# A decoder block on eight cores: experts summed on TensorE, maxima split by the upper halves of floats, another order

**Profile.** The page is one execution under the profiler, slowest core; times in us unless marked ns, Lnnn a source line. Parts: engine busy times, 40 slices in busy tenths (PEclk is TensorE's granted clock), DMA queues, the critical chain, the costliest instruction groups (busy, mean ns, idle before and its releaser), DMA issues.

```text
span 170.2 us, 4060 instructions; the slowest of 8 cores (167.8 to 170.2 us)
## 1 busy us (share of the span) xinstructions
PE 136.6 (80%) x1450; PEld 89.7 (53%) x1450; DVE 112.0 (66%) x354; ACT 73.8 (43%) x163; POOL 70.3 (41%) x195
## 2 busy tenths in 40 slices
PE   0178995496999998998999888699998798758981
PEld 0054443261676754567865344577763356527661
DVE  6656896739887669885554885987524595452641
ACT  3036724332657555247754121396651227505220
POOL 7781960302358773038443101437401597411311
PEclk9999999759999999999999975999999999999997
DMA  5999535200000800000000000000000000000000
GB/s 121 80 285 323 196 122 119 76 0 0 4 2 4 183 8 0 0 4 0 4 0 4 0 2 0 2 4 0 6 0 0 4 0 0 4 0 0 2 19 15
DMA packets 3940, 6.77 MB, mean 40 GB/s; under 512 B 1032, under 2 KB 2960, under 8 KB 3728
## 3 DMA queue, kind: packets, MB, share of 16 engines
q1 hardware_dynamic: 3488, 6.04, 12.7%
q10 hardware_dynamic: 432, 0.46, 2.2%
HBM read 5.59 MB, written 0.92 MB: 38 GB/s over the span
## 4 chain that ended last, share of the span: by engine, by line
PE 59%; DVE 20%; issue 9%; ACT 4%; POOL 3%; DMA 2%; POOLq 0%; DVEq 0%; ACTq 0%
PE ps L632 8%; PE ps L595 7%; PE ps L514 7%; PE ps L571 6%; PE ps L563 3%; PE ps L543 3%; DMA X<-x_dram 2%; PE ps L763 2%; DVE stats L979 2%; DVE hn L991 2%; DVE junk L1036 2%; POOL roots L321 2%; PE ps L467 2%; PE ps L605 2%; DVE acc L1133 2%
## 5 line engine op out<-in xcount | busy, mean ns | idle before, releaser
L880 ACT ACTIVATE probs<-ps 128x512 f32<-128x512 f32 (+1 forms) x64 | 34.4, 570 | 15.6 <-PE ps L571 15.0
L514 PE MATMUL ps<-K,Q 128*128 128x512 bf16 (+2 forms) x80 | 24.6, 349 | 3.5 <-DVE mx L1036 1.6
L321 POOL TENSOR_TENSOR roots<-mv,power 128x1 f32<-128x1 f32 x14 | 7.9, 563 | 45.2 <-DVE mv L981 44.2
L1036 DVE CUSTOM_DVE_ANT_0 junk<-ps,maskq_add 128x512 bf16<-128x512 f32 x32 | 21.4, 688 | 5.5 <-PE ps L514 5.4
L1038 DVE TENSOR_REDUCE mx<-ps 128x1 f32<-128x512 f32 (+2 forms) x32 | 18.7, 616 | 7.4 <-PE ps L514 7.3
L571 PE MATMUL ps<-Q,K 128*128 128x128 bf16 x240 | 22.8, 219 | 0.9 <-ACT probs L880 0.5
L571 PEld LDWEIGHTS ps<-Q,K 128*128 128x128 bf16 x240 | 17.9, 98 | 8.1 <-ACT probs L880 1.1
L543 PE MATMUL ps<-idle 128*128 128x512 bf16 x57 | 18.0, 389 | 0.5 <-ACT probs L880 0.4
L595 PE MATMUL ps<-probs,V 128*32 128x128 f32 x480 | 16.4, 276 | 0.2 <-ACT probs L880 0.2
L447 POOL CAST nm<-mx 128x4 bf16<-128x4 f32 x20 | 3.9, 193 | 30.9 <-DVE mx L1036 16.1
L831 ACT COPY hT<-ps 128x128 f32<-128x128 f32 x14 | 3.7, 268 | 29.1 <-PE ps L467 29.1
(11 more groups left out here) (204 smaller groups left out, 282.4 us busy)
## 6 DMA issues: line engine op xcount, KB each, us to landing
W<-weights_dram SPq DMA_DIRECT2D x2, 512.0 KB, 10.0
W<-weights_dram SPq DMA_DIRECT2D x1, 896.0 KB, 10.7
k_store<-ctx_parts SPq DMA_DIRECT2D x6, 128.0 KB
rows<-rows_dram SPq DMA_DIRECT2D x1, 516.5 KB, 9.2
K<-k_store SPq DMA_DIRECT2D x2, 192.0 KB
K<-k_store SPq DMA_DIRECT2D x3, 128.0 KB, 5.7
K<-k_store SPq DMA_DIRECT2D x1, 384.0 KB, 4.8
cT<-ctxT_dram ACTq DMA_DIRECT2D x1, 256.0 KB, 3.5
```

The lines of the kernel that those rows point to most:

```text
L321: G.tensor_tensor(roots[:, t, 0:1], mv[:, t, 2:3], power[:, 0:1], ALU.pow).then_inc(sem(f"root_ready{t}"), 1)
L514: ins = mm(dst[:, i * keys:(i + 1) * keys], Q[p][:, a, tile_of(t)], K[p][:, b, 0:keys], start=p != 2, stop=True, skip_group_check=True)
L880: A.activation(probs[:, n % PROBS, 0:width_of(n)], bank(EB[n % 2])[:, 0:width_of(n)], ACT.Exp, scale=SCALE[FOURS[q][0]]).then_inc(sem("pro ...
L1036: ins = V_.tensor_tensor_reduce(junk[:, n % 2, :], b, maskq_add[:, t, :], 1.0, NEG_EXP, ALU.add, ALU.max, to)
```

**Timings so far.**

- time, median of 3 runs: 171.45 us (170.94 to 171.46)
- the profiled execution: its own time, and its span: 171.99 us, 170.2 us
- spans of the 8 cores: 167.8 to 170.2 us
- busy: TensorE matmuls, weight loads, VectorE, ScalarE, GpSimd: 136.6, 89.7, 112.0, 73.8, 70.3 us
- chain of waits: TensorE, VectorE, issue, ScalarE, GpSimd: 59, 20, 9, 4, 3%
- mean granted clock of the profiled core: 0.954 of 2.4 GHz
- idle products: 57, 18.0 us

**Reference program.**

```python
x = x + linear_attention(layernorm(x))           # 16 heads of 8, causal
x = x + cross_attention(layernorm(x), ctx, mask) # 16 heads of 8, 512 keys
x = x + experts(layernorm(x))                    # below
x = x + window_attention(layernorm(x))           # 16 heads of 8, window of 128
x = x + cross_layer(layernorm(x), ctx)           # 8 heads of 16, with layernorms and an FFN
x = x + ternary_ffn(layernorm(x))

def experts(x, Wg, bg, We, be):
    gate = jax.nn.softmax(x @ Wg + bg, axis=-1)
    topk_vals, topk_idx = jax.lax.top_k(gate, 2)
    onehot = jax.nn.one_hot(topk_idx, 8)
    gate_sparse = jnp.einsum('bsk,bske->bse', topk_vals, onehot)
    gate_sparse = gate_sparse / jnp.sum(gate_sparse, axis=-1, keepdims=True)
    y = jnp.einsum('bsi,eoi->bseo', x, We) + be[None, None]
    return jnp.einsum('bseo,bse->bso', y, gate_sparse)
```

**Change tried.** In the experts, each half of four expert outputs is multiplied by its gates in one VectorE operation into `scaled` (tiles that later layers use as `hidden` and `squares`), and four f32 matmuls with the identity add them up in PSUM, on top of which comes the product of gates and biases. The gates are no longer divided by their sum ahead; the last operation multiplies by the reciprocal. The turned gates go to bank C[t]. The split of maxima takes as a bf16 part the upper 16 bits of the float instead of a rounded copy, with two subtractions and one copy in place of four operations. Idle products get a second target, bank C[1], between a matmul of the first attention and tile 1's next `take`. The order of all four engines is another one; the tensor string has 64 I in place of 57. The strings of the other three engines are left out here.

```diff
@@ -90,18 +90,18 @@
 
 ORDER = {
     "tensor":
-        "AAAKKAKKAAAAAAAAAAAAAAAAABAAAAAXXBXBXXXIXNXEEXBEXEIXBXNVXEKEBBXEXBENXBXEXEXENXEVXEXEXAEEXVVNXAEXAEAXEENXXAEAEA"
-        "ANVXEAEXAVEXAEAIEENAAEEAXEXAXEXVNXVXNXBEEXENEIBEVBNEVEEVIVBAIBIIABAIBIIIAIABAAIBAXIAXXBXBXXNBBEEXBXBXXEENXXEEV"
-        "ENEXXENEXXEENVEENVEEAVVVIBIIIABIBIIIIAIIBIBIBIBBIXXABXXXIXIXANXEEAENEIIEEEEVVBIIIBBIIXIIIBBIAIIVBAINIIAIEIIIIA"
-        "BBIIIBIBAB",
+        "AAKKAKAKAAAAAAAAAAAAAAABAAABAAABXXAXXXBXBXNXEEXBXEENXXEEXVXBEBNEXXEBXEXEXNEXVEEXXAEEXVXXNVEAXEEANXEAXEEXVXAENA"
+        "AXAEEXAAAEEVNEAEAEVEAAAEXXAXVNXXBEXBNEXXBNEVIEENEVBEEBVVBABAABBBIAIIIAABBAAXXAXXBXBKXBXNBXXEXXENEXEXENEXEXEVEN"
+        "EXENEVENEVEEAVVVBABIIBIIAIIBIIBBIBBABXXAXXXXIIINXXEEIAEENEIEIEEVVIIBIIIAIIBIIBVAIIIIIIIBIIBIINIXBEIIIIIIIAIIII"
+        "IIIIABIBIIIBBAIIIIB",
...
@@ -193,8 +193,7 @@
         V = [sb(f"V{p}", [P, TK if p in (1, 3) else TQ, HEADS[p], VW]) for p in range(4)]
         Q = [None] + [sb(f"Q{p}", [P, 8, S], BF16) for p in (1, 2, 3)]
         K = [None] + [sb(f"K{p}", [P, HEADS[p], S if p == 2 else SK], BF16) for p in (1, 2, 3)]
-        mx = [None] + [sb(f"mx{p}", [P, TQ, HEADS[p]]) for p in (1, 2, 3)]
-        max_rest = sb("max_rest", [P, 2, 4])
+        mx = [None] + [sb(f"mx{p}", [P, TQ, 2, HEADS[p]]) for p in (1, 2, 3)]
         nm = sb("nm", [P, 2, P], BF16)
         junk = sb("junk", [P, 2, SK], BF16)
         probs = sb("probs", [P, PROBS, 512])
@@ -211,6 +210,7 @@
         qe = sb("qe", [P, TQ, D])
         hidden = sb("hidden", [P, TQ, FC, P])
         squares = sb("squares", [P, TQ, FC, P])
+        scaled = (hidden, squares)
         rms = sb("rms", [P, TQ])
         keep, absum, alpha = sb("keep", [P, 1]), sb("absum", [P, 2]), sb("alpha", [P, 2])
         over, under = sb("over", [P, FF]), sb("under", [P, FF])
@@ -436,18 +436,20 @@
                     pool.wait_ge(sem("max_used"), UNITS_TO[q + 1])
                     if q >= 2:
                         pool.wait_ge(sem("nm_turned"), q - 1)
-                    m, rest_ = mx[p][:, t, 4 * g:4 * g + 4], max_rest[:, q % 2, :]
+
+                    both = mx[p][:, t, :, 4 * g:4 * g + 4]
+                    upper = mx[p][:].bitcast(BF16)[:, t, :, 8 * g + 1:8 * g + 8:2]
                     halves = nm[:, q % 2, :].rearrange("p (r e) -> p r e", r=2)[:, :, MAX_AT:MAX_AT + 4 * PARTS]
                     if p == 3:
                         to = halves[:, 0].rearrange("p (j a) -> p j a", a=PARTS)
+                        both, upper = [v.rearrange("p k j -> p j k") for v in (both, upper)]
                     else:
 
                         to = halves.rearrange("p r (s a) -> p r s a", a=2 * PARTS)
-                        m, rest_ = [v.rearrange("p (s r) -> p r s", r=2) for v in (m, rest_)]
-                    link(G.tensor_copy(to[..., 0], m))
-                    link(G.tensor_tensor(rest_, m, to[..., 0], ALU.subtract))
-                    link(G.tensor_copy(to[..., 1], rest_))
-                    G.tensor_tensor(to[..., 2], rest_, to[..., 1], ALU.subtract).then_inc(sem("nm_ready"), 1)
+                        both, upper = [v.rearrange("p k (s r) -> p r s k", r=2) for v in (both, upper)]
+                    link(G.tensor_tensor(both[..., 1], both[..., 0], upper[..., 0], ALU.subtract))
+                    G.tensor_tensor(to[..., 2], both[..., 1], upper[..., 1], ALU.subtract).then_inc(sem("nm_ready"), 1)
+                    G.tensor_copy(to[..., 0:2], upper).then_inc(sem("nm_ready"), 1)
                     yield
 
             take_turns(ORDER["gpsimd"], {"P": prepare(), "N": split_maxima(), "K": context(), "A": tile(0), "B": tile(1)})
@@ -520,7 +522,7 @@
 
             def turn_maxima():
                 for q, (p, t, g) in enumerate(FOURS):
-                    pe.wait_ge(sem("nm_ready"), q + 1)
+                    pe.wait_ge(sem("nm_ready"), 2 * q + 2)
                     pe.wait_ge(sem("prepared"), PREPARED["identb"])
 
                     pe.wait_ge(sem(f"q_kept{t}"), 2 * p)
@@ -539,11 +541,15 @@
                 pe.wait_ge(sem("prepared"), PREPARED["idle"])
                 for _ in range(ORDER["tensor"].count("I")):
                     n = exp_units[0]
-                    pe.wait_ge(*((sem("probs_ready"), n - 1) if n >= 2 else (sem("first_probs"), 8)))
-                    mm(bank(EB[n % 2]), idle[:, 0:P], idle[:], start=True, stop=True)
-                    yield
-
-            exp_units = [0]
+                    if c1_free[0]:
+                        pe.wait_ge(sem("KV_ready"), 1)
+                        mm(bank(C[1]), idle[:, 0:P], idle[:], start=True, stop=True)
+                    else:
+                        pe.wait_ge(*((sem("probs_ready"), n - 1) if n >= 2 else (sem("first_probs"), 8)))
+                        mm(bank(EB[n % 2]), idle[:, 0:P], idle[:], start=True, stop=True)
+                    yield
+
+            exp_units, c1_free = [0], [False]
 
             def exponentials():
                 for n, (q, u) in enumerate(UNITS):
@@ -615,6 +621,8 @@
 
             def take(p, t):
 
+                if t:
+                    c1_free[0] = False
                 turn(p, t, qn if p == 3 else hn)
                 yield
                 turned_kept(p, t)
@@ -675,12 +683,16 @@
                     mm(bank((OUT, C)[half][t]), hT[:, tile_of(t)], w("experts", half * 512, 512), start=True, stop=True).then_inc(sem(f"expert_out{t}"), 1)
                     yield
 
-                pe.wait_ge(sem(f"experts_used{t}"), 1)
-                T_.transpose(bank(OUT[t])[0:NE, 0:P], gate[:, t, :], ident[:]).then_inc(sem(f"gate_turned{t}"), 1)
-                yield
+                for half in range(2):
+                    pe.wait_ge(sem(f"experts_used{t}"), half + 1)
+                    if half:
+                        T_.transpose(bank(C[t])[0:NE, 0:P], gate[:, t, :], ident[:]).then_inc(sem(f"gate_turned{t}"), 1)
+                    for e in range(4):
+                        mm(bank(OUT[t])[:, P:2 * P], ident[:], scaled[half][:, t, e, :], start=half == 0 and e == 0, stop=False, skip_group_check=True)
+                    yield
                 pe.wait_ge(sem(f"gateT_ready{t}"), 1)
                 pe.wait_ge(sem("ebias_in"), 16)
-                mm(bank(OUT[t])[:, P:2 * P], gateT[:, tile_of(t)], ebias[:], start=True, stop=True).then_inc(sem(f"gate_bias{t}"), 1)
+                mm(bank(OUT[t])[:, P:2 * P], gateT[:, tile_of(t)], ebias[:], start=False, stop=True, skip_group_check=True).then_inc(sem(f"gate_bias{t}"), 1)
                 yield
 
             def wide(name, t):
@@ -779,6 +791,7 @@
                 yield
                 pe.wait_ge(sem("kTM_ready"), 1)
                 mm(bank(C[1]), kTM[:], V[0][:, 0].rearrange("p h e -> p (h e)"), start=True, stop=True).then_inc(sem("kv_proj"), 1)
+                c1_free[0] = True
                 yield
                 scores(1)
                 yield
@@ -944,7 +957,7 @@
                 A.activation(ge[:, t, :], gl[:, t, :], ACT.Exp, bias=gm[:, t:t + 1]).then_inc(sem(f"gate_exp{t}"), 1)
                 yield
                 act.wait_ge(sem(f"gate_turned{t}"), 1)
-                A.copy(gateT[:, tile_of(t)], bank(OUT[t])[0:NE, 0:P]).then_inc(sem(f"gateT_ready{t}"), 1)
+                A.copy(gateT[:, tile_of(t)], bank(C[t])[0:NE, 0:P]).then_inc(sem(f"gateT_ready{t}"), 1)
                 yield
                 for p in (2, 3):
                     yield from take(p, t)
@@ -1028,7 +1041,7 @@
                     p, t, g = FOURS[q]
                     dve.wait_ge(sem("max_scores"), n + 1)
                     heads = heads_of(n)
-                    to = mx[p][:, t, heads[0]:heads[-1] + 1:2 if p == 2 else 1]
+                    to = mx[p][:, t, 0, heads[0]:heads[-1] + 1:2 if p == 2 else 1]
                     b = bank(MB[n % 2])[:, 0:width_of(n)]
                     if p == 1:
                         dve.wait_ge(sem("masks_ready"), 1)
@@ -1124,23 +1137,16 @@
 
                 dve.wait_ge(sem(f"gate_exp{t}"), 1)
                 link(V_.scalar_tensor_tensor(gate[:, t, :], rank[:, t, :], 2.0, ge[:, t, :], ALU.is_lt, ALU.mult))
+                for half in range(2):
+                    dve.wait_ge(sem(f"expert_out{t}"), half + 1)
+                    V_.tensor_tensor(scaled[half][:, t], bank((OUT, C)[half][t]).rearrange("p (e d) -> p e d", e=4),
+                                     gate[:, t, 4 * half:4 * half + 4].unsqueeze(2).to_broadcast([P, 4, D]), ALU.mult).then_inc(sem(f"experts_used{t}"), 1)
+                    yield
                 link(V_.tensor_reduce(gsum[:, t:t + 1], gate[:, t, :], AX.X, ALU.add))
                 link(V_.reciprocal(grec[:, t:t + 1], gsum[:, t:t + 1]))
-                link(V_.tensor_scalar(gate[:, t, :], gate[:, t, :], grec[:, t:t + 1], None, ALU.mult))
-                yield
-                for e in range(NE):
-                    dve.wait_ge(sem(f"expert_out{t}"), e // 4 + 1)
```

(28 more changed lines are left out.)

**Effect.** New time over old: 0.972, so faster.

The kernel became faster: 167.47 us median (166.44 to 168.24), ratio to before 0.972, 95% interval 0.967 to 0.977. I had forecast 170.1 us (167.6 to 172.2): the right side, about a third of the gain (1.3 us of 4.0 us). The two medians alone give a ratio of 0.977, at the upper end of the interval. In some runs of these programs the cores of one die show a lower granted clock and the time is some per cent longer; the ratios leave such runs out, the medians do not. The slowest core's span fell from 170.2 to 164.4 us. From the page of the profile after: the span, the busy times, the granted clock in 40 slices, and the chain of waits by engine.

A forecast was written before the change was run, and what follows sets the result against it. No engine alone bounds the kernel: the chain of waits hops between TensorE and VectorE, and TensorE's clock falls twice. Terms: -2 x 0.2 - 2 x 0.3 - 0.7 + 0.4 = -1.3, so 170.1 us, range 167.6 to 172.2.

The forecast's parts named there:

- The clock at 100 us stays low, +0.4 us: Tile 1's experts, 100 to 102 us: TensorE stays at 1.2 GHz, new matmuls there cost twice, adding 0.4 us.
- The order: zero, and wide: Order of the engines' work: its change could not be costed, so it was put at zero with a wide uncertainty.
- The experts' latency gains 0.2 us a tile: Experts: 3.6 us from first product against 3.4 us, about 0.4 us less ahead of it; gain 0.2 us a tile.
- VectorE is freed of 1.4 us a tile: Experts: VectorE loses about 1.4 us of work per tile, of which 0.3 us counts on the path.
- The maxima's split gives 0.7 us: Split of maxima: three operations for four lose one 0.3 us link; queries' shift waits less; 0.7 us gained in all.
- The second target of the idle products never runs: Idle products into tile 1's scratch bank: never run, as the first comes after tile 1's fourth turn closes the bank.
- The strongest way to the other side: Tile 1: new order delays an exponential or value sum during f32 matmuls at 1.2 GHz; 172.5 us; slower overall 0.26.

**Why the prediction was right in its side and wrong in its size.**

The main cause of the measured 4 us is a pair. The new order shortens the way from tile 0's experts to tile 1's (18.0 to 14.2 us up to tile 1's layer 2), but it leaves TensorE waiting in tile 1's experts. The new code fills that wait: sums on TensorE do what eight accumulations on VectorE did, which shortens each tile's experts by 1.5 to 1.7 us in this order and keeps the clock at 2.4 GHz behind them. Neither half pays alone: the new order with the old code took 174.16 us, the new code in the old order 173.08 us (there one core's low clock ahead of the experts made it slower; the other cores gained little), together 167.47 us; the kernel before took 171.45 us, and 172.03 us beside the two halves. The price of the clock was measured by idle products, matmuls whose result nobody reads. As ratios to the kernel before:

- new order and new split with the old experts, 173.94 us: +1.1%;
- sixteen idle products in tile 1's experts added to that, 170.03 us: from 1.011 to 0.988, -2.4%, about 4 us;
- the real sums in place of accumulations and idle products: from 0.988 to 0.972, -1.5%, about 2.6 us (1.1% and 1.9 us with the ratio of the medians, 0.977).

That a filled wait is enough to hold the clock is shown by the idle products. That it is the sums which fill it in the new kernel, and not only VectorE's shorter work, is argued, with one more sign: in the old order, with the new code, the clock stayed up near 100 us on all eight cores, where it had fallen on three, though tile 1's experts took no less time there (11.5 us from the close of its layer 2, 11.4 us before).

Point by point:

- *The clock at 100 us stays low, +0.4 us.* This step failed, and the others hang on it. The clock fell there on three of eight cores before and on none after. With the new order and the old experts it fell on all eight, and with idle products put in, on none. I had read the clock on the slowest core alone, priced the new matmuls at the low level, and did not ask whether they would keep it up. The sign of the term was wrong: on the slowest core before, the fall had cost 2.2 us in its stage (28.2 against 26.0 us on a core without it). The Trainium skill says on the page "TensorE: Matmul & The Clock Gate", in the section "What's actually happening": "the default state is throttled, and activity releases the throttle." The trace agrees: TensorE busy 2.19 of 4 us, then granted clock 0.57 and 0.50; with the idle products busy 4.00 of 4 us, then 1.00.
- *The order: zero, and wide.* Failed as a term of its own. The order took 3.7 us out of the stretch from tile 0's experts to tile 1's layer 2 (18.0 to 14.2 us), and put 2.5 us more behind tile 1's experts (26.0 to 28.5 us, both without a fall of the clock). It also took away the idle products that stood in tile 1's experts: ten before, between 90.1 and 101.5 us, two in the new kernel. With the old code the clock then fell on every core and the stage behind lasted 33.3 us, so alone the order lost 1.4%. With the new split and sixteen idle products, which held the clock up, it gained 1.2%, about 2 us.
- *The experts' latency gains 0.2 us a tile: 3.6 us against 3.4 us from the first product on, 0.4 us less ahead of it.* Mis-sized, in both halves. Start to start, the first product to the closing add took 3.60 us in the new kernel's tile 0 (68.52 to 72.12), where my terms gave 3.25 us: the two products took 1.3 us together, but both groups of four sums (0.89 us each) ran after the second product's end, and I counted one. Only the turned gate's copy did not show; the bias product of 0.41 us started as the sums ended. Ahead of it, gate to first product is 0.20 us, and gate to first accumulation was 1.40 us before (65.97 to 67.37, core 1), since a shift of queries and 0.36 us of waiting stood there too. In all, gate to closing add went from 4.48 us in the kernel before to 3.80 us in tile 0. In the same new order the gain is larger: with the old experts it was 5.31 us in tile 0 (68.72 to 74.03) and 5.20 us in tile 1 (94.27 to 99.47), in the new kernel 3.80 and 3.65 us (92.41 to 96.06), 1.5 and 1.6 us less. In the old order the new code took 5.98 us in tile 0, as 1.8 us of attention matmuls stood ahead of the sums and 0.7 us ahead of the bias product. The latency is a property of the order as much as of the code. The Trainium skill, page "PSUM — Partial Sum Buffer", section "Engine vs sequencer instructions", has matmuls "start and complete in program order"; the chain of that run agrees, the first four sums waited for the queue and not for data (their product ended at 67.7 us, they started at 69.6 us).
- *VectorE is freed of 1.4 us a tile.* Right in direction: with the old experts in the new order it was busy 109.3 us, in the new kernel 105.5 us, 3.8 us less for two tiles. My 0.3 us on the path was too small for tile 1 in the new order, where with the old experts tile 0's norm stood between the accumulations and its query rows behind them: VectorE started on the rows at 99.21 us, and TensorE waited 1.50 us for them.
- *The maxima's split gives 0.7 us.* Not seen. The split itself is shorter (from its first start to its last, 0.9 us before, 0.4 us after), yet the order with the split took 173.94 us and without it 174.16 us, and the experts alone in the old order 173.59 us against 173.08 us with it. Each difference is inside the intervals. The queries' shift waited for the split maxima 7.3 us in 7 of twenty cases before and 5.8 us in 5 after, so most are split before anyone waits; that the rest is worth nothing is not shown.
- *The second target of the idle products never runs.* Right: all 64 idle products of the trace come from the old target's line (L549), none from L546.
- *The strongest way to the other side*, that the new order delays work while the new f32 matmuls run at 1.2 GHz, to 172.5 us, did not come: those of tile 1 ran at 2.4 GHz. The new order with the old experts did run at 1.2 GHz behind them and took 173.94 us, but from waiting, not from f32 matmuls.

The last 2.6 us come from the two tiles' shorter experts. From the close of a tile's layer 2 to that of its experts, the run with idle products took 10.4 and 11.4 us, the new kernel 8.9 and 9.7 us, which is 1.5 and 1.7 us less. The last stage is equal, 37.5 us, on cores whose clock did not fall near 130 us, and 38.7 us on one where it did. What stays open is why the clock falls near 130 us on three of the new kernel's cores and on six with idle products, and whether idle products in the new kernel's first stretch would take away the fall at 30 us, which no run tried.

**What to carry to other kernels.**

Before pricing work that moves to TensorE, look at what TensorE does in that stretch: if it waits there and its clock falls afterwards, the moved work can be worth more than its own length, and if it is already full, the same work only lengthens its queue. A fixed order and the code it was made for are one change; cost them together, and test each alone before giving either the credit. Padding a wait with matmuls that compute nothing is a cheap experiment: it tells the price of the clock from that of the chain. Where the metric is the slowest core, read the clock of every core: one core's low clock can make the whole time longer, as with the new code in the old order (171.3 us against 167.5 to 168.7 us on the seven others).

**What the runs showed of the hardware that was not expected.**

The same program did not treat its cores alike: before, TensorE's clock fell near 100 us on three of eight cores and not on the other five. How busy TensorE was does not tell them apart: core 3, which fell, was busy 2.71 us from 96 to 100 us, and so was core 0, which did not; core 4 of the new kernel kept its clock with 2.35 us in the same stretch. The fall cost core 3 about 2.2 us in that stage (28.2 against 26.0 us). Four of the five cores without it lost part of that again: they were at a low clock round 160 us, in a last stage of 39.6 us against core 3's 38.1 us. So the slowest core's time held only a part of the fall's price. With the new order and the old experts the fall was on all cores, and on the slowest it cost 4.5 us (32.9 us against 28.4 us with idle products).
